# A graph, mixer and expert layer on one core: spans of 80 nodes instead of 128 in the one-hots

### What does this kernel compute?

```python
def gcn_conv(x, W, b, src, dst, num_nodes):
    h = x @ W
    ...                                # self loops are added once more
    deg = jax.ops.segment_sum(jnp.ones_like(d, dtype=h.dtype), d, num_segments=num_nodes)
    dinv = jnp.where(deg > 0, jax.lax.rsqrt(deg), 0.0)
    norm = dinv[s] * dinv[d]
    msg = h[s] * norm[:, None]
    return jax.ops.segment_sum(msg, d, num_segments=num_nodes) + b
...
edge_index = jnp.stack([src, dst])
xn = _layernorm(x, axis=-1)
x = x + _L0_gnn_ref(xn, ...) + _L0_mix_ref(xn[None], ...)[0]
x = x + _L0_ffn_ref(_layernorm(x, axis=-1)[None], ...)[0]
```

### Which lines change?

A constant SPAN = 80 takes the place of G = 128 wherever a one-hot's width is meant: in the numbers compared with, the one-hots, the PSUM columns, the adds, and the bound from which an edge counts as a stray. G stays the number of edges in a column.

```diff
--- before.py
+++ after.py
@@ -27,6 +27,7 @@
 G = 128
 WIN = 8
 REACH = 64
+SPAN = 80
 LAG = 5
 KV_PER_STEP = 4
 MIX_AT = 26
@@ -257,10 +258,10 @@
         take = self.carve(self.rows_flat)
         whole, tmp, found = take(ET), take(ET), take(1)
         self.xnT = [take(2 * P).rearrange("p (k n) -> p k n", k=2) for _ in range(2)]
-        self.pairs = take(G).bitcast(BF16).rearrange("p (m e) -> p m e", e=2)
+        self.pairs = take(SPAN).bitcast(BF16).rearrange("p (m e) -> p m e", e=2)
         self.one = take(1).bitcast(BF16)[:, 0:1]
         halves = self.onehot[0][:, :, :].rearrange("p a b -> p (a b)").bitcast(BF16)
-        self.counters = [halves[:, h * EPT * G:(h + 1) * EPT * G].rearrange("p (g m e) -> p g m e", g=EPT // 2, e=2)
+        self.counters = [halves[:, h * EPT * SPAN:(h + 1) * EPT * SPAN].rearrange("p (g m e) -> p g m e", g=EPT // 2, e=2)
                          for h in range(2)]
         spare = self.carve(self.onehot[1][:, :, :].rearrange("p a b -> p (a b)"))
         self.rel = spare(ET // 2).bitcast(BF16)
@@ -301,7 +302,7 @@
                                         base=0, pattern=[[-1, 128]], channel_multiplier=1).then_inc(idn, 1)
                 nc.gpsimd.iota(self.iota[:, :], pattern=[[1, 128]], base=0, channel_multiplier=0,
                                allow_small_or_imprecise_dtypes=True).then_inc(made, 1)
-                nc.gpsimd.iota(self.pairs, pattern=[[1, G], [0, 2]], base=0, channel_multiplier=0,
+                nc.gpsimd.iota(self.pairs, pattern=[[1, SPAN], [0, 2]], base=0, channel_multiplier=0,
                                allow_small_or_imprecise_dtypes=True).then_inc(made, 1)
                 nc.gpsimd.memset(self.one, 1.0).then_inc(made, 1)
                 nc.gpsimd.iota(nominal, pattern=[[1, self.NW]], base=0, channel_multiplier=0,
@@ -397,7 +398,7 @@
                 v = Steps(dve, strays, 0, 5)
                 v.did(nc.vector.tensor_scalar(tmp, self.dstT[:, :], 0.0, None, ALU.is_lt))
                 v.settle()
-                v.did(nc.vector.scalar_tensor_tensor(out=tmp, in0=self.dstT[:, :], scalar=G - 1.0, in1=tmp, op0=ALU.is_gt,
+                v.did(nc.vector.scalar_tensor_tensor(out=tmp, in0=self.dstT[:, :], scalar=SPAN - 1.0, in1=tmp, op0=ALU.is_gt,
                                                      op1=ALU.add))
                 v.settle()
                 v.did(nc.vector.scalar_tensor_tensor(out=whole, in0=whole, scalar=1.0, in1=tmp, op0=ALU.add,
@@ -480,7 +481,7 @@
                 def hots(step, h):
                     nc.vector.tensor_tensor(
                         self.counters[h], spread(self.pairs, 1, EPT // 2),
-                        spread(self.rel[:, ds(step * EPT, EPT)].rearrange("p (g e) -> p g e", e=2), 2, G),
+                        spread(self.rel[:, ds(step * EPT, EPT)].rearrange("p (g e) -> p g e", e=2), 2, SPAN),
                         ALU.is_equal).then_inc(s["hot"], 1)
 
                 def add(step, par, h):
@@ -490,8 +491,8 @@
                     for w in range(2):
                         dve.wait_ge(s["counted"], step * 2 + 2)
                         dve.wait_ge(s["added"], step * 2 + (w + 1))
-                        at = self.aggT[0:1, ds(starts[w], G)]
-                        nc.vector.tensor_tensor(at, at, cbank[par][h][0:1, w * G:(w + 1) * G],
+                        at = self.aggT[0:1, ds(starts[w], SPAN)]
+                        nc.vector.tensor_tensor(at, at, cbank[par][h][0:1, w * SPAN:(w + 1) * SPAN],
                                                 ALU.add).then_inc(s["added"], 1)
 
                 def count(n, par, h):
@@ -578,7 +579,7 @@
                         if not isinstance(n, int) or n > 1:
                             pe.wait_ge(s["added"], n * 4 + (2 * h - 5))
                         for w in range(2):
-                            out = cbank[par][h][0:1, w * G:(w + 1) * G]
+                            out = cbank[par][h][0:1, w * SPAN:(w + 1) * SPAN]
                             for e in range(WIN):
                                 at = w * WIN + e
                                 mm = nc.tensor.matmul(out, self.one, self.counters[h][:, at // 2, :, at % 2],
@@ -677,8 +678,10 @@
 
 
         nc, NS, EPT, SL = self.nc, self.NS, self.EPT, self.SLOTS
-        idx, onehot, window = self.idx, self.onehot, self.bank[0:2]
-        ruler = self.bank[7][:, 0:G]
+        idx, window = self.idx, self.bank[0:2]
+        onehot = [hot[:, :, :].rearrange("p a b -> p (a b)")[:, 0:EPT * SPAN].rearrange("p (a b) -> p a b", b=SPAN)
+                  for hot in self.onehot]
+        ruler = self.bank[7][:, 0:SPAN]
         got = [self.sem(f"{name}_row{k}") for k in range(SL)]
         indexed, held, hot, summed, added, ruled = (self.sem(f"{name}_{k}") for k in (
             "indexed", "held", "hot", "summed", "added", "ruled"))
@@ -724,7 +727,7 @@
                     if e % WIN == 0:
                         pe.wait_ge(added, n * 2 + (w + 1))
                     pe.wait_ge(got[k], (r + 1) * 16)
-                    mm = nc.tensor.matmul(window[w][:, 0:G], self.rows[:, k, :], onehot[par][:, e, :],
+                    mm = nc.tensor.matmul(window[w][:, 0:SPAN], self.rows[:, k, :], onehot[par][:, e, :],
                                           start=(e % WIN == 0), stop=(e % WIN == WIN - 1))
                     if e % WIN == WIN - 1:
                         mm.then_inc(summed, 1)
@@ -747,7 +750,7 @@
 
                 def hots(n, par):
                     nc.vector.tensor_tensor(onehot[par][:, :, :], spread(ruler, 1, EPT),
-                                            spread(self.dstT[:, ds(n * EPT, EPT)], 2, G),
+                                            spread(self.dstT[:, ds(n * EPT, EPT)], 2, SPAN),
                                             ALU.is_equal).then_inc(hot, 1)
 
                 def indices(n, par):
@@ -768,12 +771,12 @@
                             w = e // WIN
                             dve.wait_ge(summed, n * 2 + (w + 5))
                             dve.wait_ge(added, n * 2 + (w + 2))
-                            at = self.aggT[:, ds(starts[w], G)]
-                            nc.vector.tensor_tensor(at, at, window[w][:, 0:G], ALU.add).then_inc(added, 1)
+                            at = self.aggT[:, ds(starts[w], SPAN)]
+                            nc.vector.tensor_tensor(at, at, window[w][:, 0:SPAN], ALU.add).then_inc(added, 1)
                         for rider in riders:
                             rider.dve(dve, n, par, r, e)
 
-                nc.vector.tensor_copy(ruler, self.iota[:, :]).then_inc(ruled, 1)
+                nc.vector.tensor_copy(ruler, self.iota[:, 0:SPAN]).then_inc(ruled, 1)
                 for rider in riders:
                     rider.dve_start(dve)
                 indices(0, 0)
```

### What does the profiler show before the change?

One profiled execution on the slowest core, in us unless ns is written; L12 is line 12 of the kernel. 1 busy time (PEld: TensorE's weight loads), 2 busy tenths in 40 slices (PEclk: granted clock), 3 DMA queues, 4 the chain that ended last, 5 costly groups with the idle time before them and its releaser, 6 DMA issues.

```text
span 5347.2 us, 67838 instructions
## 1 busy us (share of the span) xinstructions
PE 3794.3 (71%) x20512; PEld 3209.6 (60%) x20512; DVE 2100.1 (39%) x5406; ACT 1457.7 (27%) x3646; POOL 3824.8 (72%) x4456
## 2 busy tenths in 40 slices
PE   5777777666666666666577764588768868877883
PEld 4566666555555555555455543388658767767773
DVE  7833333444444444443455421133223322312343
ACT  2332111222222222222222200044324424423231
POOL 2226777777777777777777777777777777776677
PEclk8957888666666666666677655599869878987997
DMA  2133333232332333322333323366546646656676
GB/s 79 56 113 108 107 105 98 80 89 84 90 88 86 89 87 87 89 85 77 110 88 92 86 71 90 104 187 188 174 118 196 190 140 186 193 149 185 171 197 172
DMA packets 490706, 639.91 MB, mean 120 GB/s; under 512 B 130760, under 2 KB 400431, under 8 KB 489999
## 3 DMA queue, kind: packets, MB, share of 16 engines
q1 hardware_dynamic: 332684, 365.92, 22.9%
q0 software_dynamic: 157696, 269.98, 18.3%
HBM read 470.37 MB, written 164.69 MB: 119 GB/s over the span
## 4 chain that ended last, share of the span: by engine, by line
POOL 32%; issue 11%; PE 6%; DVE 1%; DMA 1%; ACT 1%; SPq 0%; DVEq 0%; POOLq 0%; ACTq 0%
POOL gathered_rows L708 26%; POOL expert_in_rows L1724 4%; PE bank L1848 3%; PE bank L1833 3%; POOL onehot L1993 2%; DMA gathered_rows<-g_table,idx 1%; PE bank L727 0%; ACT aggT L1884 0%; POOL held L703 0%; DVE aggT L1918 0%; SPq L84 0%; DMA work<-xm_rows 0%; PE bank L1864 0%; DMA expert_out_rows<-aggT 0%; DMA onehot<-expert_out_rows,slots 0%
## 5 line engine op out<-in xcount | busy, mean ns | idle before, releaser
L708 POOL DMA_INDIRECT gathered_rows<-g_table,idx x3328 | 3160.7, 950 | 982.2 <-issue 958.8
L727 PE MATMUL bank<-onehot,gathered_rows 128*128 128x128 f32 x6656 | 1704.5, 365 | 1182.0 <-DMA gathered_rows<-g_table,idx 1169.1
L727 PEld LDWEIGHTS bank<-onehot,gathered_rows 128*128 128x128 f32 x6656 | 1249.1, 241 | 1607.7 <-DMA gathered_rows<-g_table,idx 1048.0
L772 DVE TENSOR_TENSOR aggT<-aggT,bank 128x128 f32 x416 | 119.9, 288 | 1216.9 <-PE bank L727 1198.3
L1833 PE MATMUL bank<-nodes,aggT 128*125 x1920 | 476.0, 392 | 19.6 <-DVE aggT L1918 15.6
L749 DVE TENSOR_TENSOR onehot<-bank,dstT 128x2048 f32<-128x2048 f32 x208 | 474.8, 2283 | 0.4 <-issue 0.4
L1833 PEld LDWEIGHTS bank<-nodes,aggT 128*125 128x125 f32 x1920 | 356.2, 196 | 73.0 <-issue 27.9
L1884 ACT ACTIVATE aggT<-bank,work 128x125 f32<-128x125 f32 x960 | 270.7, 368 | 375.4 <-PE bank L1848 373.7
L1848 PE MATMUL bank<-work,aggT 128*128 128x125 f32 x1920 | 277.3, 306 | 40.7 <-ACT aggT L1884 38.2
L136 ACT ACTIVATE work<-work,eps_ln 125x1 f32<-125x1 f32 x300 | 88.3, 294 | 785.4 <-DVE work L1223 620.5
L1848 PE MATMUL bank<-work,nodes 128*128 128x125 f32 x1920 | 275.6, 305 | 36.9 <-ACT aggT L1884 36.9
(11 more groups left out here) (195 smaller groups left out, 5057.6 us busy)
## 6 DMA issues: line engine op xcount, KB each, us to landing
gathered_rows<-g_table,idx POOLq DMA_INDIRECT x3328, 2.5
aggT<-in_ffn_W SPq DMA_DIRECT2D x97, 512.0 KB, 5.7
nodes<-in_ffn_W SPq DMA_DIRECT2D x88, 512.0 KB
expert_in_rows<-zeros SPq DMA_DIRECT2D x120, 250.0 KB
work<-expert_in_rows SPq DMA_DIRECT2D x120, 224.0 KB
expert_out_rows<-aggT SPq DMA_DIRECT2D x120, 224.0 KB
xnT_tiles<-gathered_rows SPq DMA_DIRECT2D x100, 125.0 KB, 2.1
more<-xnT_tiles SPq DMA_DIRECT2D x100, 125.0 KB
```

The lines of the kernel that those rows point to most:

```text
L708: nc.gpsimd.indirect_dma_start(self.rows[:, k, :], None, table, bass.IndirectOffsetOnAxis(ap=idx[par][:, e:e + 1], axis=0)).then_inc(got[k ...
L727: mm = nc.tensor.matmul(window[w][:, 0:G], self.rows[:, k, :], onehot[par][:, e, :], start=(e % WIN == 0), stop=(e % WIN == WIN - 1))
L772: nc.vector.tensor_tensor(at, at, window[w][:, 0:G], ALU.add).then_inc(added, 1)
```

### How fast was the old version?

| what | us |
|---|---|
| kernel, median of 3 runs (lowest, highest) | 5346.17 (5340.87, 5348.09) |
| profiled execution, its own time | 5348.96 |
| profiled execution, span | 5347.2 |
| busy PE / DVE / ACT / POOL | 3794.3 / 2100.1 / 1457.7 / 3824.8 |
| granted clock of TensorE, 60 to 270 / 270 to 434 / 4860 to 5347 us | 0.99 / 0.51 / 0.90 |
| GpSimd's waits before the gathers: for issue / for the indices' copy on VectorE | 958.8 / 11.3 |
| gathers issued after 4860 us | 25 of 3328 |
| first and last one-hot of the sums | 434.0 and 4856.1 |

### Faster or slower?

The edit saved 0.73% of the run time.

| | before | after | ratio, 95% interval |
|---|---|---|---|
| first set of runs, median us | 5346.3 (6 runs) | 5307.1 (6 runs) | 0.9927 (0.9917 to 0.9938) |
| last set of runs, median us | 5359.1 (9 runs) | 5311.5 (5 runs) | 0.9910 (0.9896 to 0.9923) |
| profiled execution of the first set, its own time | 5349.0 | 5303.9 | |
| its span | 5347.2 | 5302.2 | |

What follows compares the result with a forecast made beforehand. VectorE was taken to bound the degree count and GpSimd's gather issue both sums; 52 tiles losing 1.06 us each give 55 us, the sums nothing, so 5346 - 55 = 5291 us, with 5274 to 5310 us in 8 of 10 cases.

Steps and rivals of the forecast that it cites:

- the tile is filled back to back: Degree count: VectorE is full, a node tile's 4.12 us holding two one-hots, four adds and layer norm statistics back to back.
- the 1.06 us that a tile was to lose: Degree count: each node tile loses 2 x 0.43 + 4 x 0.05 = 1.06 us; 52 tiles lose 55 us.
- The one-hots were put at 0.43 us each: Degree count: a 1.20 us one-hot shrinks from 2048 to 1280 elements, losing 0.45 us at most, say 0.43.
- The four adds were put at 0.05 us each: Degree count: each 0.27 us add loses 48 of 128 elements, 0.05 us at 1.1 ns an element.
- the fixed part of a one-hot: Degree count: the part of a one-hot's time that width leaves alone, lowering its saving from 0.45 to 0.43 us.
- the sums are slack: Both sums: GpSimd's gathers set the pace, so VectorE's shorter one-hots, matmuls and adds give nothing from 434 to 4890 us.
- the prediction's 20 us a step: Both sums: one step of 16 gathers takes 20 us, against 2.3 us of VectorE for its one-hot.
- the edges still fit: An 80-wide span against 60.2 nodes per 1024 sorted edges leaves practically no edge outside; the conditional pass stays skipped.
- The way to slower: Tail: sparser TensorE work lowers its clock, experts' matmuls take over 1.5 times as long, near 5500 us; slower: chance 0.03.
- the tail the experts' matmuls alone: After the last gather: the 450 us tail is the experts' matmuls, which the change leaves alone.

### Why was the prediction right in its direction and its place, and 7 to 16 us too far?

The measured effect is 39 us in one set of runs and 48 us in another; the forecast was 55 us, to 5291 us, with a range of 5274 to 5310 us; 5307 us was measured in the first of them, near the range's slow end.

**The main cause of the gain: VectorE has less to do in the degree count, where it is the engine that the others wait for.** Narrowing the count alone took the kernel from 5359.2 to 5312.8 us, and again from 5359.1 to 5313.1 us; narrowing the sums alone left it at 5359.2 us (ratio 1.0002, 0.9993 to 1.0011). With the count's adds alone narrowed, and nothing of TensorE's, it took 5350.1 us. A node tile of the count fell from 4.12 to 3.23 us and the first gather of the first sum began at 387.5 instead of 434.5 us. These 47 us reach the end because GpSimd's gathers, from there on, run at their own pace. That the tile is filled back to back, as the prediction had it, isn't quite so: the second add of each pair waits 0.20 us for the first, 0.40 us of the 4.12, and that wait did not shrink. The one-hots' share, the larger part of the gain, was narrowed together with their matmuls; that it is VectorE's rests on the rows, where it waits for TensorE for 0.8 us in the whole count before and 1.9 us after.

**The step that was mis-sized: the 1.06 us that a tile was to lose.** It was put together from two one-hots and four adds. A tile lost 0.89 us, so 52 tiles lost 46 us and not 55. Two terms were off. The one-hots were put at 0.43 us each; their duration fell by 0.40 us (1.20 to 0.80), and of that 0.80 us a tile 0.74 came through. The four adds were put at 0.05 us each, which their durations show (0.27 to 0.22), but with the adds alone narrowed a tile lost 0.15 us, not 0.20. The rest sits in the starts: before, the second one-hot of a tile starts 1.14 us ahead of the add that follows; after, 0.80 us, so 0.34 us of the 0.40 arrived (0.34 and the full 0.40 of the first one-hot are the 0.74), with no wait in the rows between the two. Of the adds, the one ahead of the statistics' aggregate gave back 0.01 us only: the aggregate starts 0.22 us after it before, 0.21 us now. What keeps those starts apart (the reads of the window's start registers, or the issue itself) wasn't tried and stays open. The estimate had also taken too little for the fixed part of a one-hot, 0.02 us off three eighths of 1.20 us: from 2048 to 1280 elements it fell by 0.40 us, 0.52 ns an element, where 1.20 us for 2048 is 0.59.

**That the sums are slack** held. The sums' one-hot fell by 0.8 us, and the median step of 16 gathers stayed where it was: 20.1 and 20.2 us in the first sum, 20.1 us both times in the second. (The mean of the second is 22.6 us before and after: in 20-odd of its steps GpSimd also issues the experts' gathers, which the prediction's 20 us a step leaves out.) On one chip the whole change took 5311.5 us and the count alone 5313.1 us.

**That the edges still fit** held too: both profiles have 67838 instructions, so the conditional pass stayed skipped.

**The way to slower**, a lower clock of TensorE that stretches the experts' matmuls in the tail, didn't come: the tail's granted clock was 0.89 before and 0.91 after, and the tail took 457 and 452 us; with the same changed kernel run again it was 0.89 and 458 us, so the 5 us are not the change's either. The clock did fall where the matmuls became narrower, from 0.72 to 0.71 in the first sum and from 0.76 to 0.74 in the second; over the whole span it was 0.741 to 0.745 in the four traces with narrow sums and 0.752 to 0.756 in the four with wide ones. It cost nothing there, as TensorE waits for the gathers. Nor is the tail the experts' matmuls alone: in the profile's chain from 4889 us to the end, before, they stand for 45%, GpSimd's gathers of the experts' results for 19%.

**What remains between the two sets.** In the first set the pair of traces lost 47 us up to the first gather, gave 8 back in the two sums and gained 6 in the tail; the medians differ by 39 us. The 8 us are stretched gathers: the median gather took 944 ns in both traces, and what the gathers took above it adds up to 19 us before and 27 us after. In other executions with narrow sums that sum was 15 us (the whole change with the mixer's bias in PSUM), 18 us (the whole change again) and 21 us (the sums alone), so the change doesn't bring it with it. Between executions the pace differs too: a median gather of 944 or of 947 ns, and 3 ns times 3328 is 10 us. In the last set, in the profiles of the whole change and of the count alone, it was 947 ns; the kernel before, of which that set has no profile, was 13 us slower there than in the first set, but the changed kernel only 4 us. How the unprofiled executions of the first set divided between pace and stretched gathers isn't on record, so why the one set has 39 us and the other 48 stays open, and whether they differ at all: the two intervals overlap (0.9917 to 0.9938 and 0.9896 to 0.9923).

### What carries over to other kernels?

Narrowing paid in this kernel where the engine that does the narrow work is the one that the others wait for: the same edit took 47 us from the count and nothing from two sums in which it saved VectorE 93 us and more each. A short wait that is in every period, like the 0.20 us between two adds, doesn't shrink with the width. When the estimate is built from many short instructions, size one whole period (from one instruction to its next instance) by the slope per element of rows at hand, and expect less than the sum of the durations (0.89 of 1.00 us here). An effect of 8 us seen in one pair of traces needs a second execution of the same kernel before it is laid to a change: here 29 long gathers in one place of the step became 3 with nothing changed. And compare totals only after their medians: 3169.0 and 3169.1 us of gathers were 944 ns with 27 us of stretching in the one trace, 947 ns with 18 us in the other.

### What did the runs show of the hardware?

- A gather's issue on GpSimd can be stretched when it starts while a VectorE instruction with two operands in SBUF runs: 160 gathers that started inside the mixer's add had a mean of 1.020 us and 69 took 1.00 us or more; with one operand moved to PSUM, at the same length of 0.42 us, 41 gathers had a mean of 0.945 us and none was long. Only those that started 0.05 to 0.25 us after the add's start were stretched throughout: with both operands in SBUF 66 of them, 0.99 to 1.19 us, with one in PSUM 7 of them, 0.943 to 0.947 us. Of about 17000 gathers that started with VectorE idle (eight traces), at most 4 were long. The sums' one-hot, one operand of which lies in PSUM, stretched 11 of 2365.
- Two operand tensors in SBUF are not the only case: a tensor_scalar with one (L1442 of the kernel after, 125x256 f32) had 54 of the 209 gathers that started inside it at 1.00 us or more, up to 1.08 us. No run here changed its operands.
- The Trainium skill, page "SBUF — State Buffer", section "Who interferes with whom", says that a VectorE instruction with two SBUF inputs contends with a GpSimd instruction that reads SBUF; the traces agree for the mixer's add, with the numbers above. The same section reports that tensor_tensor was not seen to stall DMA, and infers as the reason that making descriptors needs the write interface only; here the issue of an indirect gather was stretched by up to 0.25 us beside a tensor_tensor, and the measurement decides.
- The sums' matmul fell from 128 to 80 columns, by 37.5%, and its mean only from 365 to 346 ns, with weight loads of 241 to 245 ns beside it. From 4000 to 4500 us, at a granted clock of 0.87 before and after, these matmuls were busy for 138.6 and 129.0 us, 7% less. At this size the columns are a small part of what the profile counts for it.
- The pace of the gathers differed between executions by 3 ns in 944: a median of 944 ns in three traces and of 947 ns in five. Two profiles of the same set on the same chip, one with the sums alone narrowed and one with the count alone, had one each. A kernel that is one long row of gathers shows that as 10 us.
